# Query stages: mean square on VectorE, and each item scaled after the next item's sums

**Profile.** One profiled execution on the slowest core, in us unless ns is written; L12 is line 12 of the kernel. 1 busy time (PEld: TensorE's weight loads), 2 busy tenths in 40 slices (PEclk: granted clock), 3 DMA queues, 4 the chain that ended last, 5 costly groups with the idle time before them and its releaser, 6 DMA issues. The chain is left out here.

```text
span 1783.2 us, 23594 instructions
## 1 busy us (share of the span) xinstructions
PE 1588.7 (89%) x8286; PEld 1318.2 (74%) x8286; DVE 936.2 (53%) x1612; ACT 730.7 (41%) x1419; POOL 645.9 (36%) x612
## 2 busy tenths in 40 slices
PE   7799999999999697788999999999999998754677
PEld 5578888888888475676778888888888876643567
DVE  6525555555555656446424444444444464657972
ACT  5434444444444343336334343433333344434532
POOL 4524334443443200015423334333333330126951
PEclk9999999999999997799999999999999999866888
DMA  7410101100111163528231112021020207341002
GB/s 268 154 39 18 40 9 48 41 23 30 41 49 39 49 212 130 189 69 289 88 100 28 50 43 68 12 77 53 25 66 25 89 12 226 128 170 74 18 6 75
DMA packets 99932, 141.41 MB, mean 79 GB/s; under 512 B 20512, under 2 KB 64704, under 8 KB 95760
## 3 DMA queue, kind: packets, MB, share of 16 engines
q1 hardware_dynamic: 99856, 140.43, 24.0%
HBM read 118.88 MB, written 29.88 MB: 83 GB/s over the span
## 5 line engine op out<-in xcount | busy, mean ns | idle before, releaser
L67 PE MATMUL x_c_kp<-x_w_hi,x_ct_hi 128*128 128x512 f32 x512 | 210.1, 410 | 11.9 <-POOL x_ct_lo L757 8.5
L67 PE MATMUL x_c_vp<-x_w_hi,x_ct_hi 128*128 128x512 f32 x512 | 211.9, 414 | 2.0 <-ACT x_c_vv L614 2.0
L763 POOL TENSOR_TENSOR x_c_krr<-x_c_kms,minus_half 128x4 f32<-128x4 f32 x128 | 129.1, 1009 | 228.8 <-DVE x_c_kms L672 228.8
L69 PE MATMUL x_c_kp<-x_w_hi,x_ct_lo 128*128 128x512 f32 x512 | 201.3, 393 | 0.0
L68 PE MATMUL x_c_kp<-x_w_lo,x_ct_hi 128*128 128x512 f32 x512 | 200.6, 392 | 0.0
L69 PE MATMUL x_c_vp<-x_w_hi,x_ct_lo 128*128 128x512 f32 x512 | 200.5, 392 | 0.0
L68 PE MATMUL x_c_vp<-x_w_lo,x_ct_hi 128*128 128x512 f32 x512 | 200.2, 391 | 0.0
L614 ACT ACTIVATE x_c_vv<-x_c_vp 128x512 f32<-128x512 f32 x128 | 76.6, 599 | 300.6 <-PE x_c_vp L69 300.6
L757 POOL TENSOR_TENSOR x_ct_lo<-x_ct_raw,x_ct_hi 128x512 fp32r<-128x512 f32 x62 | 79.6, 1284 | 306.1 <-ACT x_ct_hi L600 306.1
L605 ACT ACTIVATE x_c_ksq<-x_c_kp 128x512 f32<-128x512 f32 x128 | 76.5, 598 | 212.6 <-PE x_c_kp L69 212.6
L768 POOL TENSOR_TENSOR x_c_k_lo<-x_c_kT,x_c_k_hi 128x512 fp32r<-128x512 f32 x114 | 147.0, 1289 | 0.0
(11 more groups left out here) (305 smaller groups left out, 3580.0 us busy)
## 6 DMA issues: line engine op xcount, KB each, us to landing
x_ct_raw<-ctxT SPq DMA_DIRECT2D x64, 256.0 KB, 2.7
x_o_raw<-wo SPq DMA_DIRECT2D x64, 256.0 KB, 6.2
x_q_raw<-wq SPq DMA_DIRECT2D x14, 1024.0 KB, 5.5
x_q_raw<-wkv SPq DMA_DIRECT2D x8, 1024.0 KB, 5.9
q_scratch<-x_ocur SPq DMA_DIRECT2D x32, 256.0 KB, 2.3
x_c_qcur<-q_scratch SPq DMA_DIRECT2D x16, 512.0 KB, 4.2
o_scratch<-x_ocur SPq DMA_DIRECT2D x16, 512.0 KB, 3.0
x_o_oraw<-o_scratch SPq DMA_DIRECT2D x32, 256.0 KB, 3.6
```

Source lines behind the costliest of these rows:

```text
L67: pe.matmul(out, a_hi, b_hi, start=first, stop=False)
L69: return pe.matmul(out, a_lo, b_hi, start=False, stop=last)
L763: pool.tensor_tensor(krr[:, j, :], kms[:, j, :], c.minus_half[:, 0:GRP], ALU.pow).then_inc(krr_done, 1)
```

**Timings so far.**

| what | value |
|---|---|
| median of 3 runs | 1783.66 us (1782.98 to 1786.05) |
| profiled execution, its own time | 1784.93 us |
| profiled execution, span | 1783.2 us |
| TensorE matmul busy | 1588.7 us, 89% |
| VectorE busy | 936.2 us, 53% |
| ScalarE busy | 730.7 us, 41% |
| GpSimd busy | 645.9 us, 36% |
| GpSimd mean square, L400 | 36 times, mean 1288 ns, 46.4 us |
| GpSimd power, L405 | 36 times, mean 1008 ns, 36.3 us |
| VectorE scale, L390 | 36 times, mean 691 ns; idle before it 46.3 us, ended by L405 |

**Computes.**

```python
def _rmsnorm(x, w):
    xf = x.astype(jnp.float32)
    var = jnp.mean(xf * xf, axis=-1, keepdims=True)
    return (xf * jax.lax.rsqrt(var + EPS)).astype(x.dtype) * w
...
q = (hidden_states @ Wq.T).reshape(bsz, q_len, H, HD).transpose(0, 2, 1, 3)
...
q = _rmsnorm(q, q_norm_w)
```

**Change tried.** In the query stage VectorE makes the mean square itself, right after the sums of an item, and scales item i-1 after the sums and mean square of item i. The low half of a weight group is made after that scale. GpSimd keeps the power alone. After the last item the last scale stands by itself.

```diff
@@ block.vector
-            make_lo(1)
-            made = 2
-            for i in range(n_norm):
-                dve.wait_ge(sq_done, i + 1)
-                dve.tensor_reduce(ss[:, i % 2, :], sq[:].rearrange("p (g n) -> p g n", g=GRP), AX.X,
-                                  ALU.add).then_inc(ss_done, 1)
-                while made < split_by(i):
-                    make_lo(made)
-                    made += 1
+            def scale(i):
                 dve.wait_ge(rr_done, i + 1)
                 if i >= 2:
                     dve.wait_ge(turn_ready, i - 1)
...
                                   rr[:, i % 2, :].unsqueeze(2).to_broadcast([P, GRP, HD]),
                                   ALU.mult).then_inc(nrm_done, 1)
 
+            make_lo(1)
+            made = 2
+            for i in range(n_norm):
+                dve.wait_ge(sq_done, i + 1)
+                dve.tensor_reduce(ss[:, i % 2, :], sq[:].rearrange("p (g n) -> p g n", g=GRP), AX.X,
+                                  ALU.add).then_inc(ss_done, 1)
+                dve.wait_ge(ss_done, i + 1)
+                dve.tensor_scalar(ms[:, i % 2, :], ss[:, i % 2, :], 1.0 / HD, eps, ALU.mult, ALU.add).then_inc(ms_done, 1)
+                if i:
+                    scale(i - 1)
+                while made < split_by(i):
+                    make_lo(made)
+                    made += 1
+            scale(n_norm - 1)
+
@@ block.gpsimd
             for i in range(n_norm):
-                pool.wait_ge(ss_done, i + 1)
-                pool.tensor_scalar(ms[:, i % 2, :], ss[:, i % 2, :], 1.0 / HD, eps, ALU.mult,
-                                   ALU.add).then_inc(ms_done, 1)
                 pool.wait_ge(ms_done, i + 1)
```

**Estimate beforehand.** VectorE was taken to bound items 2 to 11 of each query stage, TensorE the rest. Ten turns save 9.6 us, two stages 19 us; less 2 us for losses, 17 us remain, giving 1766.7 us, range 1763 to 1773.

**After the run.** The kernel now needs 0.95% less time.

| kernel | median | lowest to highest | runs |
|---|---|---|---|
| before, same session | 1783.59 us | 1782.68 to 1786.89 | 6 |
| after | 1769.28 us | 1763.07 to 1772.89 | 6 |

The ratio of after to before is 0.9905, 95% interval [0.9888, 0.9921]: 14.3 us shorter between the medians. The profiled execution of after took 1769.59 us; its span is 1767.8 us against 1783.2 us, so 15.4 us shorter.

What follows compares the result with a forecast made beforehand.

Steps and rivals of the forecast that it cites:

- ten turns: VectorE's rounds from sum to sum, items 2 to 11 of each query stage, where its own list was taken to set the pace.
- A turn falls from 4.66 to about 3.7 us, ten turns give 9.6 us a stage.: Query stages, items 2 to 11: VectorE's turn loses its wait for GpSimd's power; two stages give 19 us.
- the 0.2 us assumed: Each VectorE turn of the query stages: estimated time of the mean square made there, from GpSimd's 0.19 us.
- The wait exists because the mean square is stretched to 2.16 us beside the low half.: Query stages: VectorE waits 1.18 us as GpSimd's mean square, 0.19 us when VectorE is idle, delays the power.
- After item 11 TensorE is the limit in both kernels, so the lead is kept.: Query stages after item 11: TensorE, about 3.24 us an item, sets the pace, so the saving lasts to the stage's end.
- I take 2 us off for slower loads, a stretched power and a low clock.: Query stages: 2 us of the 19 us gain lost to less load time, a stretched power and a low clock.
- The rival, TensorE at the lower clock for most items, 1801 us,: Query stages: 30 items at 4.4 us against 3.24 add about 35 us; slower by over 0.2% had chance 0.02.
- the item of 4.4 us: One TensorE query-stage item before the change, 36.04 to 40.48, after a 2.13 us wait, taken as the low-clock price.

**Why the prediction was right.**

Forecast were 1766.7 us with a range of 1763 to 1773, that is, 17 us of gain. Measured were 1769.28 us over 6 runs (1783.59 us before) and 1765.65 us over 4 more (1782.51 us before), 14.3 and 16.9 us of gain. Direction and mechanism held; the size held in part by luck, as told below.

**The main cause.** In ten turns of each query stage VectorE set the pace, and it stood still in every one of them for GpSimd's power of -1/2, 1.18 us a turn, 23.6 us in all. Scaling each item behind the next item's sums takes that wait away: VectorE's whole wait for the power fell from 46.3 to 1.0 us, its turn from 4.66 to 3.60 us, and the two stages became 9.42 and 8.80 us shorter. With the deferred scale alone, the mean square left on GpSimd, the kernel took 1764.55 us (ratio 0.9896 [0.988, 0.9913]). With the mean square on VectorE alone it took 1784.49 us (0.9997 [0.9985, 1.0009]). The deferral is the whole gain; the other half of the change is worth nothing that these runs can show.

**"A turn falls from 4.66 to about 3.7 us, ten turns give 9.6 us a stage."** Held. Turns without a wait measured 3.60 us. The ten turns averaged 3.71 us in the first stage and 3.66 us in the second, as some waited for ScalarE's square (0.41 us at one sum, after a weight load that ScalarE waited 2.03 us for), and became 9.53 and 10.01 us shorter. The small mean square costs the 0.2 us assumed: with the mean square left on GpSimd a turn without a wait is 3.39 us. It must wait for the sum to end (0.72 us from sum to mean square, where the next instruction otherwise starts after 0.60 us), and the scale starts 0.08 us behind it.

That the stages gained 9.42 and 8.80 us and not the 9.53 and 10.01 us of their ten turns comes from three other parts. The second weight group landed later, ahead of any turn (1.22 and 1.32 us lost). The two items before the ten turns, which had also waited for the power (1.41 us each), became together 1.56 and 1.57 us shorter, which the prediction had left out. And from item 12 to the stage's end 0.45 and 1.46 us were given back.

**"The wait exists because the mean square is stretched to 2.16 us beside the low half."** Half right. The stretch sets where the power starts, but removing the stretch is not what helps. With the low half placed after the scale the mean square fell to 0.19 us in all items, and the kernel took 1792.86 us, slower, because nothing covered the 1.41 us of waiting any more. With the scale deferred but the mean square stretched as before (46.4 us in all), it still took 1771.36 us. What counts is whether the result is needed before VectorE has other work to do.

**"After item 11 TensorE is the limit in both kernels, so the lead is kept."** Nearly. TensorE's transposes are about 3.2 us apart there before and after, and after the change the sum then waits for the square, which waits for TensorE. Before the change VectorE's sums came only 2.69 us apart there at first and made up ground on TensorE, which goes with the 0.45 and 1.46 us given back.

**"I take 2 us off for slower loads, a stretched power and a low clock."** That the total came out near 17 us is luck, as its parts were wrong. The loads cost a few tenths within the ten turns; the late second weight group is no effect of shorter turns, as it is loaded before them. The power was not stretched at all: 1.01 us in all 36 items, as it starts 0.44 us before the low half (57.90 and 58.34). The granted clock in the stages did not fall, it rose from 0.95 to 0.98 and from 0.93 to 0.94; the shorter waits left no item at the lower level (1.2 GHz) of the kind seen before, where 4.4 us followed a wait of 2.13 us. Outside the query stages 2.8 us were lost in the first trace of the changed kernel (0.87 us between the stages and 1.96 us behind them) and 4.2 us in the second (3.1 and 1.0 us). The parts between and behind the stages differ by up to 5.3 and 5.7 us among the traces of all the kernels, so this loss need not come from the change. Part of it are extra waits of TensorE of about 2.1 us each in the second context stage, together with more packets on the code-loading queue (62 and 53 against 44). Why both traces of this kernel have them is open.

**The rival, TensorE at the lower clock for most items, 1801 us,** did not occur: in the query stages of the changed kernel only matmuls at the very start of a stage ran at the lower level (1.2 GHz), 0.43 us apart in place of 0.23. The rival's price was also set too low. In the item of 4.4 us that it was taken from, only seven of the matmuls were 0.43 us apart and the others 0.23 to 0.38; with all 12 at 0.43 us they alone take an estimated 5.2 us.

What the move of the mean square costs is not shown. Without it the two stages were 20.2 us shorter than before in place of 18.2, but 1.88 us of the difference is the later weight group at the start of the second stage, and the ten turns were not shorter (37.42 and 36.66 us without it, 37.09 and 36.60 us with it).

**What to carry to other kernels.**

Where an engine waits in each turn for a short chain on another engine, first look for work that can stand between the request and the use, one item later if the buffers allow it; moving a link of the chain to another engine can be worth nothing, as here. Test the two halves of such a change apart: the one that reads best in the profile (the 2.16 us instruction) need not be the one that pays. And where VectorE needs a GpSimd result soon, keep the GpSimd instruction from starting just behind a VectorE subtraction of two SBUF tensors. Last, before a difference of 2 us between two traces is given to an instruction, look where it lies: here it lay in a load that landed later.

**What the runs showed of the hardware.**

A small GpSimd instruction that starts while VectorE subtracts two SBUF tensors (128x2048, 2.28 us) is held up: started 0.17 us behind the subtraction, the mean square took 2.16 us in place of 0.19 and ended 0.05 us after it (64.02 and 63.97). When the mean square was out of the way, the power, started 0.17 us behind the subtraction, took 2.98 us in place of 1.01 and ended 0.87 us after it. Started 0.15 or 0.44 us ahead of it, the power kept its 1.01 us and the subtraction its 2.28 us. Beside a scale with one input in PSUM the mean square kept 0.19 us and the power 1.01 us. The Trainium skill says this in "SBUF — State Buffer", section "Who interferes with whom": a VectorE instruction with two SBUF inputs contends with a GpSimd instruction that reads SBUF. The same section says that the order of issue decides which of the two is blocked. The traces agree where VectorE was first. They do not show the reverse for the power, which ran ahead of the subtraction and did not delay it; a larger GpSimd subtraction (128x512, 42.06 to 43.34) did stretch VectorE's to 2.76 us in the kernel with the low half placed after the scale:

```profile
42.73 2.76 DVE L376 TENSOR_TENSOR x_q_wq_lo<-x_q_raw,x_q_wq_hi 128x2048 fp32r<-128x2048 f32 x1
```

```profile
42.06 1.28 POOL L409 TENSOR_TENSOR x_ct_lo<-x_ct_raw,x_ct_hi 128x512 fp32r<-128x512 f32 x1
```

In the profile "issue" is time in which an engine waited for nothing that the profile shows. The waits of TensorE of this kind were not expected. In the first trace of the changed kernel one of 2.12 us stands before a matmul of the second context stage, and the mean granted clock of the 18.5 us around it (the third number from the end of the second row) is 0.91, where it is 1.00 in the 56 us before:

```profile
1286.95 0.51 PE L67 MATMUL x_c_scp<-x_c_k_hi,x_c_q_hi 128*128 128x512 f32 x1 [2.12 <-issue]
```

```profile
1275.54:1294.00 18.46, 16.34 (x80) 13.40 (x79) 6.85 (x15) 6.91 (x16) 5.64 (x6) 0.91 0.01 3
```

The Trainium skill, "Runtime: NRT & Kernel Launch", section "Instruction fetch mechanics", says that code is loaded in blocks of 16 KiB and that a taken branch to code outside the loaded window stalls the engine. The packet size agrees (0.72 MB in 44 packets, 16.4 KB each). That these waits are such stalls is a reading of two traces, not shown by an experiment.
